# Ten of sixteen normalised tiles transposed by DMA, a third code buffer, and the last output group split in two

## The edit

- For tiles 0 to 9 `pe_tr` and `act_trev` are gone. SyncE issues a DMA transpose from `x1b` straight to `stage` in their place; the similarity matmuls, the store and the reuse of `x1b` wait for its semaphore. Tiles 10 to 15 go as before.
- The codes of tile 13 get a buffer of their own (`xyo[2]`, on the memory of `xy[2]`), and the load of the codes of tile 2 moves behind the last stores.
- The output group of the last tile's second half is two groups of 256 columns in two PSUM banks, each with its own add and its own statistics.
- `silu` of gate tile 9 is two calls with two `act_h` between them, and the final scalings of two tiles stand in other places of ScalarE's order.

```diff
+NDT = 10
-    xyo = [at(201, 1024, U16), at(205, 1024, U16)]
+    xyo = [at(201, 1024, U16), at(205, 1024, U16), at(140, 1024, U16)]
+    xyo_of = lambda i: 2 if i == NT - 3 else i % 2
+    xyo_turn = lambda i: {NT - 3: 0, NT - 1: NT // 2 - 2}.get(i, i // 2)
...
+            if 0 <= i - 2 < NDT:
+                transpose_x1(sp, i - 2)
             if i >= 5:
                 store_xy(sp, i - 5)
...
                 load_xy(sp, 1)
-                load_xy(sp, 2)
...
         store_x1t(sp, NT - 1)
+        load_xy(sp, 2)
         sp.wait_ge(s_arg, 1)
...
+    def transpose_x1(sp, i):
+        sp.wait_ge(s_x1b, i + 1)
+        if i >= 2:
+            sp.wait_ge(s_x1st[i % 2], 16 * (i // 2))
+            sp.wait_ge(s_sims, i - 1)
+        sp.dma_start_transpose(stage[i % 2].rearrange("p (k c) -> p k c", k=KC), x1b[i % 2]).then_inc(s_xT[i % 2], 16)
...
     def pe_sims(t, i):
-        t.wait_ge(s_trev, i + 1)
+        if i < NDT:
+            t.wait_ge(s_xT[i % 2], 16 * (i // 2 + 1))
+        else:
+            t.wait_ge(s_trev, i - NDT + 1)
...
+    def pe_out_last(t, p):
+        bank = ps[(5, 2)[p]]
+        if p == 0:
+            t.wait_ge(s_acc, NCY * 8 - 3)
+        for ic in range(KC):
+            t.matmul(bank[:, 0:256], hs_block(NCY - 1, ic)[:, 384:512],
+                     half(wd, 1)[:, ic * 512 + p * 256:ic * 512 + (p + 1) * 256], start=(ic == 0), stop=False)
+        for ec in range(KC):
+            m = t.matmul(bank[:, 0:256], sT[(4 * NCY - 1) % 6][:, ec * 128:(ec + 1) * 128],
+                         half(we, 1)[:, ec * 512 + p * 256:ec * 512 + (p + 1) * 256], start=False, stop=(ec == KC - 1))
+        m.then_inc(s_outp, 1)
...
             pe_y_half(t, i, 1)
-            if i >= 3:
-                pe_tr(t, i - 3)
             if blocks:
...
-        pe_tr(t, 7)
         pe_sims(t, 6)
...
-        pe_tr(t, 8)
         pe_sims(t, 7)
...
-        pe_tr(t, 9)
         pe_sims(t, 8)
...
-        for k in range(8):
+        for k in range(7):
             pe_out(t, NCY - 1, k)
+        for p in range(2):
+            pe_out_last(t, p)
...
     def act_norm(sc, i):
         if i >= 2:
-            sc.wait_ge(s_tr, i - 1)
+            if i - 2 < NDT:
+                sc.wait_ge(s_xT[i % 2], 16 * (i // 2))
+            else:
+                sc.wait_ge(s_tr, i - 1 - NDT)
...
-            if i >= 3:
-                act_trev(sc, i - 3)
...
-        act_silu(sc, 9)
-        for i in range(4, 8):
-            act_h(sc, 2, i)
+        act_silu_part(sc, 9, 0)
+        act_h(sc, 2, 4)
+        act_h(sc, 2, 5)
+        act_silu_part(sc, 9, 1)
+        act_h(sc, 2, 6)
+        act_h(sc, 2, 7)
...
+    def dve_acc_last(v, p):
+        a = acc[NT - 1][:, 512 + p * 256:512 + (p + 1) * 256]
+        v.wait_ge(s_outp, NCY * 8 + p)
+        if p == 0:
+            v.wait_ge(s_acc, NCY * 8 - 8)
+        v.tensor_tensor(a, a, ps[(5, 2)[p]][:, 0:256], ALU.add).then_inc(s_acc, 1)
+        v.wait_ge(s_acc, NCY * 8 + p)
+        m = v.bn_stats(bn4[:, 12 + 6 * p:18 + 6 * p], a)
+        if p == 1:
+            m.then_inc(s_ln2, 1)
```

More of the change, by code:

```diff
@@ L117, in build_nc @@
     rden = at(200.875, 4, F32)
-    xyo = [at(201, 1024, U16), at(205, 1024, U16)]
+    xyo = [at(201, 1024, U16), at(205, 1024, U16), at(140, 1024, U16)]
+    xyo_of = lambda i: 2 if i == NT - 3 else i % 2
+    xyo_turn = lambda i: {NT - 3: 0, NT - 1: NT // 2 - 2}.get(i, i // 2)
     junk = at(203, D, BF16)
+    bn4 = at(200.25, 24, F32)
     bn2 = [at(200 + i / 16, 12, F32) for i in range(2)]
@@ L162, in build_nc @@
                                             sem("s_x1b"), sem("s_x1"))
+    s_xT = [sem("s_xT0"), sem("s_xT1")]
     s_tr, s_trev, s_sims, s_c1, s_ex, s_x2, s_c2 = (sem("s_tr"), sem("s_trev"), sem("s_sims"), sem("s_c1"),
@@ L165, in build_nc @@
     s_x1st = [sem("s_x1st%d" % i) for i in range(3)]
-    s_xyst = [sem("s_xyst0"), sem("s_xyst1")]
+    s_xyst = [sem("s_xyst%d" % i) for i in range(3)]
     s_wg = [sem("s_wg0"), sem("s_wg1")]
@@ L291, in sync_all @@
         sp.wait_ge(s_out_sp, 16 * 6)
+    def transpose_x1(sp, i):
[4 more added lines that the diff above has]
+        sp.dma_start_transpose(stage[i % 2].rearrange("p (k c) -> p k c", k=KC), x1b[i % 2]).then_inc(s_xT[i % 2], 16)
     def store_x1t(sp, i):
-        sp.wait_ge(s_trev, i + 1)
+        if i < NDT:
+            sp.wait_ge(s_xT[i % 2], 16 * (i // 2 + 1))
+        else:
+            sp.wait_ge(s_trev, i - NDT + 1)
         sp.dma_start(x1t_h[i], stage_of(i)).then_inc(s_x1st[slot_of(i)], 16)
@@ L311, in store_xy @@
         sp.wait_ge(s_x2, i + 1)
-        sp.dma_start(xy_h[i], xyo[i % 2]).then_inc(s_xyst[i % 2], 16)
+        sp.dma_start(xy_h[i], xyo[xyo_of(i)]).then_inc(s_xyst[xyo_of(i)], 16)
     def load_x1T(sp, n):
@@ L319, in load_xy @@
     def load_xy(sp, q):
+        if q == 2:
+            sp.wait_ge(s_xyst[2], 16)
         if q < NT:
-            sp.wait_ge(s_xyst[q % 2], 16 * (q // 2 + 1))
+            sp.wait_ge(s_xyst[xyo_of(q)], 16 * (xyo_turn(q) + 1))
         sp.dma_start(xy[q % 3], xy_h[(q // 4 % NCH) * 4 + q % 4]).then_inc(s_xy[q % 3], 16)
@@ L586, in pe_tr @@
         t.wait_ge(s_x1b, i + 1)
-        if i == 0:
+        if i == NDT:
             t.wait_ge(s_id, 16)
-            t.wait_ge(s_wk, KC)
         else:
-            t.wait_ge(s_trev, i)
+            t.wait_ge(s_trev, i - NDT)
         for k in range(KC):
@@ L635, in pe_up @@
         else:
-            t.wait_ge(s_trev, NT)
+            t.wait_ge(s_trev, NT - NDT)
         rhs = x1T[n % 2].rearrange("p (t k c) -> p k t c", t=4, k=KC)
@@ L896, in act_trev @@
     def act_trev(sc, i):
-        sc.wait_ge(s_tr, i + 1)
+        sc.wait_ge(s_tr, i - NDT + 1)
         if 2 <= i < NT - 2:
@@ L910, in act_exp @@
         sc.wait_ge(s_ex, i + 1)
-        if i >= 2:
-            sc.wait_ge(s_xyst[i % 2], 16 * (i // 2))
+        if xyo_turn(i) > 0:
+            sc.wait_ge(s_xyst[xyo_of(i)], 16 * xyo_turn(i))
         src = ex[:, 0:256].rearrange("p (h i) -> p i h", h=HEADS)
-        sc.activation(xyo[i % 2][:, 0:512].rearrange("p (i h b) -> p i h b", h=HEADS, b=2),
+        sc.activation(xyo[xyo_of(i)][:, 0:512].rearrange("p (i h b) -> p i h b", h=HEADS, b=2),
                       src[:, :, :, None].to_broadcast([128, 64, HEADS, 2]), AF.Copy, scale=XS).then_inc(s_x2, 1)
@@ L931, in act_silu, with act_silu_part @@
         sc.activation(mw[q % 2], mw[q % 2], AF.Silu, scale=1.0 / XS).then_inc(s_silu, 1)
+    def act_silu_part(sc, q, p):
+        if p == 0:
+            sc.wait_ge(s_arg, q + 1)
+        a = mw[q % 2][:, p * 2048:(p + 1) * 2048]
+        m = sc.activation(a, a, AF.Silu, scale=1.0 / XS)
+        if p == 1:
+            m.then_inc(s_silu, 1)
     def act_h(sc, n, i):
@@ L937, in act_h @@
         if n == 1 and i == 2:
-            sc.wait_ge(s_xyst[1], 16 * NT // 2)
+            sc.wait_ge(s_xyst[1], 16 * (NT // 2 - 1))
         sc.activation(hs_block(n, i), up_bank(n * 8 + i)[:], AF.Silu).then_inc(s_h, 1)
@@ L999, in scalar_all @@
         act_norm(sc, 7)
-        act_trev(sc, 6)
         act_exp(sc, 5)
@@ L1004, in scalar_all @@
         act_norm(sc, 8)
-        act_trev(sc, 7)
         act_exp(sc, 6)
@@ L1010, in scalar_all @@
         act_stat(sc, 10)
-        act_trev(sc, 8)
         act_exp(sc, 7)
@@ L1015, in scalar_all @@
         act_stat(sc, 11)
-        act_trev(sc, 9)
         act_exp(sc, 8)
@@ L1024, in scalar_all @@
         act_norm(sc, 12)
+        act_trev(sc, 11)
         act_stat(sc, 13)
-        act_trev(sc, 11)
         act_exp(sc, 10)
@@ L1171, in act_cycle @@
             act_gev(sc, n, tt)
+            if tt == 0 and last and done > 0:
+                act_fin(sc, done - 3)
         act_silu(sc, q)
@@ L1190, in act_cycle @@
             if i == (7 if n == NCY - 1 else 5):
-                if last:
+                if n == NCY - 1:
                     act_fin(sc, done + 1)
@@ L1301, in dve_c2 @@
         v.reduce_sum(den4, ex[:, 768:800].rearrange("p (h a) -> p h a", h=HEADS), axis=AX.X).then_inc(s_c2, 1)
-        if i >= 2:
-            v.wait_ge(s_xyst[i % 2], 16 * (i // 2))
-        v.tensor_scalar(xyo[i % 2][:, 768:1024], ex[:, 512:768], -1.5, 0.0, ALU.add, ALU.max)
+        if xyo_turn(i) > 0:
+            v.wait_ge(s_xyst[xyo_of(i)], 16 * xyo_turn(i))
+        v.tensor_scalar(xyo[xyo_of(i)][:, 768:1024], ex[:, 512:768], -1.5, 0.0, ALU.add, ALU.max)
         v.wait_ge(s_c2, b + 1)
@@ L1307, in dve_c2 @@
         v.wait_ge(s_c2, b + 2)
-        v.tensor_tensor(xyo[i % 2][:, 512:768].bitcast(BF16).rearrange("p (h j) -> p h j", h=HEADS),
+        v.tensor_tensor(xyo[xyo_of(i)][:, 512:768].bitcast(BF16).rearrange("p (h j) -> p h j", h=HEADS),
                         ex[:, 256:512].rearrange("p (h j) -> p h j", h=HEADS),
@@ L1378, in dve_acc @@
         if n == NCY - 1 and tt == 3:
-            if h == 0:
-                v.wait_ge(s_fin, NT - 4)
+            v.wait_ge(s_fin, NT - 4)
             v.wait_ge(s_acc, idx + 1)
[L1382 to L1385, removed]
```

(19 more changed lines are left out.)

## The program it belongs to

```python
# u: (4, 4096, 1024)
a = -softplus(A_diag)
bu = einsum('bld,nd->lbn', u, Bmat)
x_t = a * x_{t-1} + bu_t                       # scan over the 4096 steps
y = einsum('lbn,on->blo', xs, Cmat) + einsum('bld,od->blo', u, Dmat)
x1 = layernorm(u + layernorm(gelu(y)))

q = x1 @ W_q.T ; sim = q . keys                # two halves, 4 heads, 64 keys
scores, indices = top8 of the sums of top8 x top8     # of 4096 experts
w = silu((x1 . down_embed[indices]) * softmax(scores))
experts = sum of w * up_embed[indices]
dense = silu(x1 @ W_up.T) @ W_down.T           # inner width 4096
out = layernorm(x1 + dense + experts)
```

## The kernel as it stood

| what | value |
|---|---|
| time, median of 3 runs | 1165.1 us (1165.08 to 1166.2) |
| profiled execution, its own time | 1164.58 us |
| its span, slowest core (all cores) | 1163.0 us (1161.8 to 1163.0) |
| TensorE (PE) matmul busy | 1150.4 us, 99% |
| VectorE (DVE) busy | 988.8 us, 85% |
| ScalarE (ACT) busy | 608.5 us, 52% |
| GpSimd (POOL) busy | 235.4 us, 20% |
| chain that ended last, by engine | PE 91%, DMA 3%, DVE 2%, issue 1%, ACT 1% |
| mean granted TensorE clock, core by core | 0.998 to 0.999 |

### Its profile

How to read it: one execution, slowest core, us unless ns; L and a number is a source line. 1 busy time by engine, 2 the same in 40 slices (tenths; PEclk the granted TensorE clock), 3 DMA queues, 4 the chain that set the end, 5 groups by cost and what they waited for, 6 DMA issues and landing times.

```text
span 1163.0 us, 16680 instructions; the slowest of 8 cores (1161.8 to 1163.0 us)
## 1 busy us (share of the span) xinstructions
PE 1150.4 (99%) x5476; PEld 524.6 (45%) x5476; DVE 988.8 (85%) x1072; ACT 608.5 (52%) x667; POOL 235.4 (20%) x343
## 2 busy tenths in 40 slices
PE   9999999999999999999999999999999999999997
PEld 4444444444444444444444444444444444444443
DVE  4555788989999999999999798897979797979775
ACT  7005577898856554544534352535353435758572
POOL 5002333276000002020000102100000130737350
PEclk9999999999999999999999999999999999999999
DMA  9999422279922238995132649913144798233133
GB/s 158 169 168 198 91 91 91 74 191 211 179 64 55 65 48 154 148 156 123 44 82 74 108 95 128 184 37 74 37 96 86 131 126 152 60 86 100 46 91 118
DMA packets 117011, 127.56 MB, mean 110 GB/s; under 512 B 72640, under 2 KB 73152, under 8 KB 115264
## 3 DMA queue, kind: packets, MB, share of 16 engines
q0 software_dynamic: 22752, 54.31, 29.2%
q1 hardware_dynamic: 93744, 71.68, 26.2%
q10 hardware_dynamic: 432, 0.51, 0.2%
HBM read 141.97 MB, written 16.78 MB: 136 GB/s over the span
## 4 chain that ended last, share of the span: by engine, by line
PE 91%; DMA 3%; DVE 2%; issue 1%; ACT 1%; POOL 0%; DVEq 0%; ACTq 0%; POOLq 0%; SPq 0%
PE ps L671 19%; PE ps L623 19%; PE ps L639 19%; PE ps L661 19%; PE ps L544 5%; PE ps L566 4%; PE ps L559 4%; DMA arena<-u_pre 3%; PE ps L491 2%; PE ps L607 2%; DMA arena<-arena 0%; PE ps L593 0%; DVE arena L1272 0%; POOL arena L332 0%; DVE arena L1254 0%
## 5 line engine op out<-in xcount | busy, mean ns | idle before, releaser
L931 ACT ACTIVATE arena<-arena 128x4096 bf16<-128x4096 bf16 x64 | 231.3, 3615 | 244.2 <-DVE arena L1350 244.2
L671 PE MATMUL ps<-arena 128*128 128x512 bf16 x1024 | 241.7, 379 | 0.6 <-DMA arena<-arena 0.6
L661 PE MATMUL ps<-arena 128*128 128x512 bf16 x1024 | 241.7, 379 | 0.0
L623 PE MATMUL ps<-arena 128*128 128x512 bf16 x1024 | 227.8, 379 | 0.8 <-ACT arena L927 0.4
L639 PE MATMUL ps<-arena 128*128 128x512 bf16 x1024 | 226.6, 379 | 0.6 <-ACT arena L939 0.6
L623 PEld LDWEIGHTS ps<-arena 128*128 128x128 bf16 x1024 | 99.5, 98 | 123.7 <-issue 5.2
L639 PEld LDWEIGHTS ps<-arena 128*128 128x128 bf16 x1024 | 100.1, 98 | 121.8 <-issue 1.8
L671 PEld LDWEIGHTS ps<-arena 128*128 128x128 bf16 x1024 | 100.1, 98 | 121.6 <-issue 1.1
L661 PEld LDWEIGHTS ps<-arena 128*128 128x128 bf16 x1024 | 100.2, 98 | 120.8
L1350 DVE TENSOR_TENSOR arena<-arena 128x4096 bf16<-128x4096 bf16 x64 | 146.4, 2287 | 2.8 <-DVE arena L1342 0.5
L1335 DVE TENSOR_TENSOR arena<-arena 128x4096 bf16<-128x4096 bf16 x64 | 146.3, 2286 | 2.4
(11 more groups left out here) (121 smaller groups left out, 936.9 us busy)
## 6 DMA issues: line engine op xcount, KB each, us to landing
arena<-x1t_h SPq DMA_DIRECT2D x16, 1024.0 KB, 7.6
arena<-xy_h SPq DMA_DIRECT2D x64, 256.0 KB, 3.4
arena<-det POOLq DMA_DIRECT2D x32, 256.0 KB, 6.6
arena<-u_tok SPq DMA_DIRECT2D x16, 512.0 KB, 4.5
arena<-wupt POOLq DMA_DIRECT2D x32, 256.0 KB, 9.9
arena<-wdnt POOLq DMA_DIRECT2D x32, 256.0 KB, 10.4
arena<-uem POOLq DMA_DIRECT2D x32, 256.0 KB, 15.3
out<-arena POOLq DMA_DIRECT2D x10, 512.0 KB, 3.0
```

What stands on the lines that cost most here:

```text
L623: m = t.matmul(ps[h][:], x1T[n % 2][:, tt * D + kc * 128: tt * D + (kc + 1) * 128], half(wg, h)[:, kc * 512:(kc + 1) * 512], start=(kc == ...
L661: t.matmul(bank[:], hs_block(n, ic)[:, tt * 128:(tt + 1) * 128], half(wd, h)[:, ic * 512:(ic + 1) * 512], start=(ic == 0), stop=False)
L671: m = t.matmul(bank[:], sT[(4 * n + tt) % 6][:, ec * 128:(ec + 1) * 128], half(we, h)[:, ec * 512:(ec + 1) * 512], start=False, stop=(ec = ...
L931: sc.activation(mw[q % 2], mw[q % 2], AF.Silu, scale=1.0 / XS).then_inc(s_silu, 1)
```

## On the chip

Run time stayed within half a per cent, up by 0.24%.

| what | before | after |
|---|---|---|
| time, median | 1165.08 us (13 runs) | 1168.28 us (13 runs) |
| ratio to before | | 1.0024, 95% interval 1.0016 to 1.0031 |
| profiled execution, its own time | 1164.58 us | 1168.21 us |
| spans of the eight cores | 1161.8 to 1163.0 us | 1157.7 to 1166.6 us |
| TensorE matmul busy | 1150.4 us, 99% | 1144.5 us, 98% |

A forecast was written before the change was run, and what follows sets the result against it. TensorE was taken to bound the kernel before and after. Removed transposes (4.5 us) and the split last group (0.6 us) gave 5.1 us, so 1160.0 us; half a microsecond for a new wait made 1160.5 us, range 1158.8 to 1164.2 us.

The forecast's parts named there:

- the 5.1 us forecast: Whole kernel: 4.5 us off TensorE's queue plus 0.6 us at the end, before half a microsecond kept back.
- One group holds the queue for 0.45 us, so ten are 4.5 us.: TensorE's queue: each group of eight transposes takes 0.45 us; removing ten groups saves 4.5 us.
- off the path: ScalarE: its copies of the ten tiles go too, but were counted as no gain.
- The split of the last group saves 0.6 us at the end.: After the last matmul: add and statistics, 0.69 us each, work on 256 columns, not 512; some 0.6 us go.
- The transposes on the DMA queues should hide.: DMA queues: transposes land after 3.1 us median, 18.5 us worst; similarity matmuls come about two tiles later, 10 to 14 us each.
- I keep half a microsecond back for a new wait: Whole kernel: half a microsecond allowed for a new wait, moving the forecast from 1160.0 to 1160.5 us.
- The strongest way to a slower kernel is a late load of tile 2's key codes, 1168 us.: Load behind the last stores lands late, VectorE stands still some 8 us without slack: 1168 us; slower overall 0.07.
- the chance of 0.07: Whole kernel: probability given to a slower result; faster by over 0.2% had 0.81, within 0.2% had 0.12.
- VectorE takes the gain back.: Second stage: VectorE, 98.55 of 100 us busy, can take back the gain unless it enters as much earlier.

## Looking back

### Why the prediction was wrong

The forecast was 1160.5 us, from 4.5 us off TensorE's queue, 0.6 us off the end, and half a microsecond kept for a new wait. The measured time is 1168.28 us, against 1165.08 us before. **The main cause is a wait that the change made: ScalarE and VectorE stand until the store of tile 10's codes has landed, because tile 12's codes go into the same buffer, and that store now takes up to 18.7 us instead of at most 11.6 us.** With the third code buffer given to tile 12 in place of tile 13, so that nobody waits for that store, the kernel took 1162.46 us, 0.27% under the kernel before. That is 3.5 us under the 1165.91 us measured beside it, of the 5.1 us forecast.

*One group holds the queue for 0.45 us, so ten are 4.5 us.* Right in kind, a little large. On core 7 the last output group began at 1151.54 us before (the row below) and at 1147.84 us after: 3.7 us.

```profile
1151.54 1.89 PE L661 MATMUL ps<-arena 128*128 128x512 bf16 x8
```

The end of the first stage shows where the rest went. The group behind the last similarity matmuls began at 285.07 us before and at 281.77 us after, so 3.3 of the 4.5 us had arrived. From 240 to 300 us TensorE now waits four times for ScalarE, and before once (core 7, after and before):

```profile
PE ps L611 <- ACT arena L938: 0.3, 1, 0.3
PE ps L660 <- ACT arena L893: 0.2, 1, 0.2
PE ps L644 <- ACT arena L960: 0.2, 1, 0.2
PE ps L578 <- ACT arena L893: 0.2, 1, 0.2
...
PE ps L593 <- ACT arena L905: 0.2, 1, 0.2
```

Taken from one group's start to the next, the four cost 1.6 us and the one 0.4 us: the 1.2 us that are missing there. So ScalarE, which the forecast held to be off the path, set TensorE's pace in four places. The second stage gave 0.4 us back, which I can't assign.

*The split of the last group saves 0.6 us at the end.* Right. On core 7 the way from that start to the end of the span went from 10.46 to 9.86 us, and the add and the statistics from 0.69 to 0.42 and 0.43 us. Together 4.3 us: 1162.0 to 1157.7 us, on a core that the wait didn't hit. With neither DMA nor TensorE transposing the ten tiles, and the 1 MB load of the first four tiles sent early, all cores were there too (1157.9 to 1158.9 us).

*"The transposes on the DMA queues should hide."* This is the step that failed. They do hide: no compute engine waited for one in the profiled execution. But I only asked whether they would come in time, not what else uses the queue with how little room. The traces before had the answer: the store of tile 10's codes, issued 5.4 us behind a 1 MB load on the same queue, landed at 279.7 us on core 5, and ScalarE needed its buffer at 280.6 us. The DMA share was 0.88 from 260 to 268 us and 1.01 from 268 to 276 us on that core, so the DMA engines were all but full there, and 0.9 us of room is used up when the store lands 1 us later.

*"I keep half a microsecond back for a new wait."* This is the term that was mis-sized. The wait was 5.8 us of TensorE on the slowest core. The eight similarity matmuls behind it took 3.37 us from their start to the next group's start, where eight such matmuls take 1.73 us on core 7; the group after them took 1.89 us. That is 1.8 us more, and the granted clock was 0.50 from 287 to 289 us (the lower level, 1.2 GHz) and 0.91 from 290.4 to 292.3 us. Ahead of that TensorE had stood still. The rows of core 2, then of core 7:

```profile
279.33 1.89 PE L628 MATMUL ps<-arena 128*128 128x512 bf16 x8
287.04 3.57 PE L628 MATMUL ps<-arena 128*128 128x512 bf16 x8 [5.82 <-ACT arena L938]
290.41 2.06 PE L660 MATMUL ps<-arena 128*128 128x512 bf16 x8
292.30 3.62 PE L644 MATMUL ps<-arena 128*128 128x512 bf16 x15
...
278.32 3.62 PE L628 MATMUL ps<-arena 128*128 128x512 bf16 x16
281.77 1.89 PE L660 MATMUL ps<-arena 128*128 128x512 bf16 x8
283.50 3.62 PE L644 MATMUL ps<-arena 128*128 128x512 bf16 x16
```

The Trainium skill, page "TensorE: Matmul & The Clock Gate", section "Wait — 56ns, not 53.3ns?", gives 426.7 ns from one 512-column matmul to the next at the clock of 1.2 GHz. The trace is close to that: 3.37 / 8 = 0.421 us. Core 2 was also 1.0 us behind core 7 ahead of the wait (279.33 against 278.32 us), and the wait is 6.0 us when it is taken from start to start (279.33 + 1.73 to 287.04 us). 1.0 + 6.0 + 1.8 is 8.8 of the 8.9 us between the two cores.

*The strongest way to a slower kernel is a late load of tile 2's key codes, 1168 us.* The time came out right for another reason, and by luck: with that load back in its old place, and the old buffers, the kernel still took 1168.58 us. The direction of the thought was good (a code transfer in a full DMA system), the transfer was the wrong one, and the chance of 0.07 far too small. I had not listed which transfers somebody waits for in that stretch.

*VectorE takes the gain back.* It didn't come to that. It was 98.65 us busy from 400 to 500 us on core 2, as before, and from 300 us on TensorE waited once on each core, 0.7 to 0.8 us, for ScalarE.

What makes the store late is shown only in part.

- Eight transposes of the identity put on TensorE in each of the ten places, with the DMA transposes kept, left the store late (up to 17.5 us), and the kernel took 1170.67 us. So TensorE's earlier finish isn't needed.
- Plain copies in place of the DMA transposes, with the ten tiles left untransposed, left it late too (up to 17.5 us, 1166.66 us). So most of it isn't the transposing.
- With all ten tiles transposed on TensorE again it landed after at most 12.7 us (1164.4 us).
- Without the ten DMAs, with TensorE about as early and ScalarE copying the untransposed tiles, it landed after at most 14.9 us (1162.26 us), and after at most 11.0 us when the 1 MB load of the first four tiles also left early (1161.29 us).

So the lateness goes with the move of ten tiles from TensorE and ScalarE to ten more DMAs of 256 KB on SyncE's queue. Two things are not told apart: every run with the ten DMAs also lacks ScalarE's ten copies, and every run without them has these copies. A kernel with both was not run. If it is the DMAs, how they do it stays open: the last was issued some 40 us before that store, and had landed 3.0 to 3.1 us later on every core. The landings come from one profiled execution of each kernel; the times agree with them.

The slow cores are tied to their neighbours in number (0 and 1, 2 and 3, 4 and 5, 6 and 7). In the twelve executions the comparison keeps there are 48 such pairs. In 36 of them exactly one core took over 1162 us, and in only one both did. From 260 to 268 us core 6 moved 122 GB/s while core 7 moved 260 GB/s, and in the next 8 us it was the other way round. The store of core 7 left at 264.47 us and that of core 6 at 265.70 us (core 6 first, then core 7, in each stretch):

```profile
260.00:268.00 8.00, 7.76 (x42) 3.63 (x42) 7.18 (x24) 7.73 (x14) 5.80 (x11) 1.00 0.69 122
260.00:268.00 8.00, 8.00 (x44) 3.74 (x43) 7.10 (x18) 7.73 (x12) 6.04 (x11) 1.00 0.98 260
...
268.00:276.00 8.00, 7.78 (x42) 3.54 (x41) 7.28 (x24) 7.85 (x12) 6.83 (x13) 1.00 1.06 268
268.00:276.00 8.00, 7.78 (x43) 3.51 (x41) 7.36 (x26) 7.15 (x12) 6.84 (x13) 1.00 1.06 175
```

Over the profiled executions of all ten kernels, before and after included, the core of a pair whose store left later (each on its own clock from its own first instruction) also waited longer for the landing in 35 of 40 pairs. The Trainium skill, page "HBM Reference", section "Specifications (TRN2)", says that the two cores of a pair share one memory domain's bandwidth. The rows fit that, but no run here ran a core without its neighbour, so it isn't shown.

### What to carry to other kernels

Before adding DMAs to a queue, list every transfer that somebody waits for in the busiest stretch behind them, and subtract its landing from the moment of need; here a margin of 0.9 us became a stall of 5.8 us. Each core must be looked at, for one late core sets the time. A spare buffer belongs to the tile whose predecessor's store has the least room. Here it was tile 12 and not tile 13, and that choice alone was worth 5.8 us.

### What the runs showed of the hardware that I had not expected

- With ten more DMAs of 256 KB on the queue, plain or transposing, that had landed long before, and without ScalarE's ten copies, a store issued at 265 to 268 us took up to 17.5 to 19.4 us. With all tiles on TensorE again it took at most 12.7 us.
- Two neighbouring cores can be served very unequally for a few us: in one execution the same store took 6.4 us on core 7 and 17.9 us on core 6, and over 48 pairs of neighbours only one had both cores above 1162 us.
- One TensorE wait of 5.8 us cost 1.8 us more through the clock behind it: 0.50 granted from 287 to 289 us, 0.91 from 290.4 to 292.3 us, and 1.00 on core 7 from 283 to 295 us.
